# A mixture-of-experts stage inside a four-layer kernel: half of the second expert matrix multiplied undivided, GpSimd left with row moves alone, routing's waits reordered

## The chip, the cores and the metric

The kernel runs on one core of a Trainium2 chip. The metric is the device time of one execution in microseconds (us), as the median of several runs.

## The reference, cut to what matters

Four layers are applied to x (625 rows of 256): a relational graph layer, a mixture of experts, a graph attention layer and a slice attention. The change lies in the second one and in the few microseconds on either side of it.

```python
B, S, D, H, E, K = (8, 256, 256, 1024, 8, 2)
gate_scores = x @ Wg.T + bg
topk_scores, topk_idx = top_k(gate_scores, 2); topk_probs = softmax(topk_scores)
combine = sum(topk_probs[..., None] * one_hot(topk_idx, 8), axis=-2)
for e in range(8):
    h = relu(x @ W1[e].T + b1[e])      # 256 -> 1024
    y = h @ W2[e].T + b2[e]            # 1024 -> 256
    out = out + combine[..., e:e + 1] * y
```

Here each of the 625 rows is sent to its two best experts only, and the results are added to the layer's input (the residual). All of it is float32.

## The kernel before, in words

**The rows in tiles.** Routing counts on the chip how many rows each expert gets and gives every (row, expert) pair a place in one of MT = 17 tiles of 128 rows: one tile for each of the 8 experts, and 9 more for what doesn't fit, whose expert is known only at run time. For each tile t the kernel loads the two matrices of its expert (w1 and w2, 1 MB each, by SyncE's DMA queue), gathers the tile's rows (an indirect DMA of GpSimd, `gather`), multiplies, scales by the probabilities, and adds the result to the rows of `acc` in HBM (an indirect DMA with an add, `scatter`). When all scatters have landed, `acc` is loaded back into X.

**Divided products.** A float32 product is made of three products of fp32r operands: each operand is divided into a high part (a rounded copy) and a low part (the rest), and `mm3` multiplies high by high, high by low and low by high. For the weights ScalarE makes the high parts (`high1`, `high2`: 2,048 columns each, in two pieces), and the low parts are raw minus high: VectorE takes the first 1,280 columns (`low1`, `low2`) and GpSimd the other 768 (its own `low1`, `low2`). The low parts take the place of the raw ones in memory.

**The loop over tiles**, written out by hand for each engine, in order:

- TensorE: `hidden(t)` (12 products of 512 columns), `turn_rows(t+1)` (2 transposes), `outputs(t-1)` (24 products of 256 columns), `turn_hidden_rows(t)` (8 transposes).
- VectorE: `hidden_low_rows(t-1)`, `low1(t+1)`, `bias(t)`, `rows_low(t+1)`, `low2(t)`.
- ScalarE: `hidden_high(t-1)`, `high1(t+1)`, `rows_high(t+1)`, `high2(t)`, `scale(t-1)`. The scaled result `ys` has one buffer, so `scale` waits until the scatter before has landed.
- GpSimd: `low1(t+1)`, `gather(t+3)`, `low2(t)`, `scatter(t-1)`. `hidden` and `outputs` wait for both engines' low parts.
- SyncE: w1 of tile t after `hidden(t-3)`, then w2 of tile t after `outputs(t-3)` (three slots).

**Around it.** The last chunk's normalisation ends while TensorE runs 20 idle products (`keep_clock`, WARM second_norm; each is two records in the trace). Then come the chunk's transposes, its gate scores, some 20 small steps on VectorE, the products "slots" that turn one-hot matrices Q and Rt into the list of rows (`gidx`), the transposes of the combined probabilities, the products "probs", and 5 products with b2 whose result VectorE adds to X. Only then X is stored to `acc`, and only then TensorE starts `turn_rows(0)`. S.route counts routing's steps. After the experts, GpSimd converts the matrix C, TensorE turns it, runs 18 idle products, and ScalarE and VectorE normalise X for the third layer.

Of the kernel before, what the change touches and what calls it, by code (L numbers as in the profile page):

```python
# [6 lines left out]
P = 128  # L7
# [63 lines left out]
LOW_DVE = 1280  # L71
# [5 lines left out]
WARM = dict(second_norm=20, third_norm=18, last_norm=24,  # L77
# [16 lines left out]
def layout(nc):  # L94
# [92 lines left out]
    W1, W2 = [P, KD, HID], [P, HB, DIM]  # L187
    T.w1h, T.w1l, T.w1raw, T.w2h, T.w2l, T.w2raw = [], [], [], [], [], []

    def both(name, shape, high, low, raw):  # L190
        high.append(put(name + "h", shape, F32R))
        pos = at.pos
        low.append(put(name + "l", shape, F32R))
        at.pos = pos
        raw.append(put(name + "raw", shape, F32))

    at.pos = w_pos
    both("w1s0", W1, T.w1h, T.w1l, T.w1raw)
# [12 lines left out]
    assert at.pos <= a_pos, (at.pos, a_pos)
# [197 lines left out]
gap topf pick picks less slot0 whole sum0 sum1 sum2 sum3 base slot1 slot pslot at2 ati lane tile atf here Q there  # L409
# [39 lines left out]
def load_everything(sp, nc, S, T, D, rows, acc, b1rows, out):  # L449
# [50 lines left out]
    sp.wait_ge(S.c_step, TYPES - 1)  # L500
    matrix1(1, 1)
    matrix2(1, 1)
    sp.wait_ge(S.b1r_out, 16)
    sp.dma_start(T.b2[:, :], D.L0_ffn_b2).then_inc(S.b1r_out, 16)
    sp.dma_start(T.b1[:, :, :].rearrange("p e h -> p (e h)"),
                 b1rows.rearrange("b n -> (b n)").partition_broadcast(P)).then_inc(S.b1_in, 16)
    matrix1(2, 2)
# [51 lines left out]
def pool_program(pool, nc, S, T, rows, acc):  # L559
# [49 lines left out]
    def low1(t):  # L609
        pool.wait_ge(S.w1_high, 2 * t + 2)  # L610
        w = T.w1raw[t % SLOTS][:, :, :].rearrange("p k h -> p (k h)")[:, LOW_DVE:]
        nc.gpsimd.tensor_tensor(T.w1l[t % SLOTS][:, :, :].rearrange("p k h -> p (k h)")[:, LOW_DVE:], w,  # L612
                                T.w1h[t % SLOTS][:, :, :].rearrange("p k h -> p (k h)")[:, LOW_DVE:].bitcast(F32),
                                ALU.subtract).then_inc(S.w1_low2, 1)

    def low2(t):
        pool.wait_ge(S.w2_high, 2 * t + 2)
        w = T.w2raw[t % SLOTS][:, :, :].rearrange("p b o -> p (b o)")[:, LOW_DVE:]
        nc.gpsimd.tensor_tensor(T.w2l[t % SLOTS][:, :, :].rearrange("p b o -> p (b o)")[:, LOW_DVE:], w,
                                T.w2h[t % SLOTS][:, :, :].rearrange("p b o -> p (b o)")[:, LOW_DVE:].bitcast(F32),  # L620
                                ALU.subtract).then_inc(S.w2_low2, 1)

# [6 lines left out]
    def scatter(t):  # L629
        pool.wait_ge(S.y_scaled, t + 1)  # L630
        if t:
            pool.wait_ge(S.scattered, 16 * t)
        nc.gpsimd.indirect_dma_start(acc[:, :], bass.IndirectOffsetOnAxis(ap=T.sidx[:, t:t + 1], axis=0),  # L633
                                     T.ys[:, :], None, compute_op=ALU.add).then_inc(S.scattered, 16)

    low1(0)
# [61 lines left out]
def act_program(act, nc, S, T, D, R):  # L698
# [165 lines left out]
    def part(t, c0, c1):  # L864
        return t.rearrange("p a b -> p (a b)")[:, c0:c1]

    def high1(t):
        act.wait_ge(w1_in(S, t), arrived1(t))
        for c0, c1 in ((0, LOW_DVE), (LOW_DVE, KD * HID)):
            A.activation(part(T.w1h[t % SLOTS][:, :, :], c0, c1), part(T.w1raw[t % SLOTS][:, :, :], c0, c1),  # L870
                         ACT.Copy).then_inc(S.w1_high, 1)

    def high2(t):
        act.wait_ge(w2_in(S, t), arrived(t))
        for c0, c1 in ((0, LOW_DVE), (LOW_DVE, HB * DIM)):
            A.activation(part(T.w2h[t % SLOTS][:, :, :], c0, c1), part(T.w2raw[t % SLOTS][:, :, :], c0, c1),
                         ACT.Copy).then_inc(S.w2_high, 1)
# [22 lines left out]
    def hidden_high(t):  # L900
        act.wait_ge(S.h_turned, t + 1)
        A.activation(T.hh[:, :], R.flat[:, 1024:2048], ACT.Relu).then_inc(S.hh_ready, 1)

    def scale(t):
        act.wait_ge(S.y_done, t + 1)
        if t:
            act.wait_ge(S.scattered, 16 * t)
        else:
            act.wait_ge(S.route, routed("share"))
        A.activation(T.ys[:, :], R.banks[:, 4 + t % 2, 0:DIM], ACT.Identity,  # L910
# [3 lines left out]
    A.activation(T.gp[:, 1, :], T.gp[:, 0, :], ACT.Exp).then_inc(S.route_act, 1)  # L914
    act.wait_ge(S.route_pe, routed_pe("combT"))
    act.wait_ge(S.out_done, 2 * CH)
    A.activation(T.combT[:, 0:4 * P], R.flat[0:EXPERTS, 1536:1536 + 4 * P], ACT.Copy)
    A.activation(T.combT[:, 4 * P:], R.flat[0:EXPERTS, 1024:1024 + P], ACT.Copy).then_inc(S.route_act, 1)
    high2(0)
    high1(1)  # L920
    rows_high(0)
    rows_high(1)
    for t in range(MT):
        if t:
            hidden_high(t - 1)
            if t + 1 < MT:
                high1(t + 1)
                rows_high(t + 1)
            high2(t)
            scale(t - 1)  # L930
    hidden_high(MT - 1)
    scale(MT - 1)

    for c in range(CH):
# [3 lines left out]
        A.activation(T.CT[:, c, :], R.flat[:, 1024 * (c % 2):1024 * (c % 2) + NP], ACT.Copy).then_inc(S.ct_ready, 1)  # L938
    ln(1, 2)
# [100 lines left out]
def pe_program(pe, nc, S, T, R):  # L1040
# [179 lines left out]
    gate_scores(last)  # L1220

# [951 lines left out]
```

## Time and profile before

| | |
|---|---|
| median of 3 runs | 583.93 us (583.52, 583.93, 589.01) |
| profiled execution | 588.72 us, of which the span of the core 586.8 us |
| TensorE, VectorE, ScalarE, GpSimd busy | 480.5, 424.1, 332.2, 205.0 us |
| mean granted TensorE clock | 0.939 of full speed |
| moved by DMA | 55.88 MB, 95 GB/s in the mean |

The span is the time from the core's first instruction to its last; 1.9 us lie around it. GpSimd has the smallest share of busy time over the whole span, but nearly all of it is in the stage of the experts.

### The profile page before, as it was taken

The numbers are of one execution on the slowest core, as the hardware profiler recorded it, in microseconds if no ns is written. First come the engines' busy times: TensorE is split into PE (matmuls) and PEld (weight loads), VectorE is DVE, ScalarE is ACT, GpSimd is POOL, SyncE is SP. The second block draws the span as 40 slices with busy tenths as digits, with TensorE's granted clock in tenths as the row PEclk, the third lists the DMA queues.
The fourth block names the chain that finished last, engine by engine and source line by source line (L and its number), as shares of the span: only waits on it lengthen the run. The fifth ranks groups of instructions, "written<-read, shape, count | busy, mean of one in ns | idle before, by whom it ended". The sixth has DMA issues, their size and how long they took to land.

```text
span 586.8 us, 7741 instructions
## 1 busy us (share of the span) xinstructions
PE 480.5 (82%) x2605; PEld 370.0 (63%) x2605; DVE 424.1 (72%) x772; ACT 332.2 (57%) x617; POOL 205.0 (35%) x144
## 2 busy tenths in 40 slices
PE   1699999898899999577888788786567677889998
PEld 1456555466667888556777677675466544568866
DVE  7999999995553457435899899998226999554741
ACT  1687899996446755133756656654144867624320
POOL 6000000001000000023999999997240666820200
PEclk9999999999999999857999999998778678999999
DMA  7012100000013100693788888982170000000001
GB/s 222 1 36 72 38 1 2 1 1 3 1 38 117 47 11 18 225 382 128 263 244 291 266 254 289 268 252 61 19 205 1 1 0 2 1 1 1 1 1 44
DMA packets 38275, 55.88 MB, mean 95 GB/s; under 512 B 3613, under 2 KB 32570, under 8 KB 38106
## 3 DMA queue, kind: packets, MB, share of 16 engines
q1 hardware_dynamic: 34312, 50.26, 25.5%
q0 software_dynamic: 3264, 4.46, 4.4%
q10 hardware_dynamic: 658, 0.64, 0.3%
q8 instruction: 23, 0.38, 0.3%
q14 instruction: 18, 0.15, 0.1%
HBM read 51.00 MB, written 4.34 MB: 94 GB/s over the span
## 4 chain that ended last, share of the span: by engine, by line
PE 43%; DVE 18%; POOL 18%; issue 11%; ACT 7%; DMA 2%; DVEq 1%; SPq 0%; POOLq 0%; ACTq 0%
PE PS L1121 12%; POOL acc L633 5%; PE PS L1385 4%; PE PS L1043 4%; PE PS L1044 4%; PE PS L1045 4%; PE PS L1050 3%; PE PS L1088 3%; POOL pr L679 3%; DVE A L1621 2%; DVE ko L1614 2%; ACT off L722 2%; DMA acc<-ys,sidx 2%; PE PS L1524 1%; POOL w1s2l L612 1%
## 5 line engine op out<-in xcount | busy, mean ns | idle before, releaser
L1121 PE MATMUL PS<-z,Ar 128*128 128x512 f32 x400 | 104.9, 407 | 1.7 <-ACT Ar L751 1.7
L1121 PEld LDWEIGHTS PS<-z,Ar 128*128 128x128 f32 x400 | 74.4, 188 | 19.1 <-ACT Ar L751 2.1
L751 ACT ACTIVATE Ar<-A 128x640 fp32r<-128x640 int16 x80 | 58.2, 732 | 19.2 <-PE PS L1121 14.7
L1621 DVE TENSOR_TENSOR A<-A,PS 128x480 f32 x81 | 52.4, 647 | 3.9 <-PE PS L1088 2.9
L1088 PE MATMUL PS<-ko,oh 128*128 128x480 f16 x162 | 46.9, 378 | 8.8 <-DVE ko L1614 4.8
L679 POOL TENSOR_TENSOR pr<-em,CT 128x640 f32<-128x640 f32 x20 | 38.1, 1908 | 39.1 <-DVE em L1997 39.1
L626 POOL DMA_INDIRECT xg<-rows,gidx x17 | 30.9, 1816 | 50.7 <-DVE sfill L1868 47.9
L1614 DVE TENSOR_SCALAR ko<-iota,eT 128x480 f16<-128x480 f16 x162 | 47.8, 337 | 0.0
L722 ACT ACTIVATE off<-iotap,eT 128x128 f16<-128x128 f16 x135 | 47.2, 388 | 0.0
L633 POOL DMA_INDIRECT acc<-ys,sidx x17 | 42.9, 2524 | 11.9 <-ACT ys L910 9.4
L584 POOL MEMSET before<- 128x128 f16 x1 | 0.2, 209 | 124.9 <-DVEq L1707 124.9
L1043 PE MATMUL PS<-wh,xTh 128*128 128x512 f32 x80 | 35.8, 448 | 5.2 <-DVE z L1659 3.8
L1659 DVE TENSOR_TENSOR z<-PS,z 128x512 fp32r<-128x512 f32 x40 | 27.4, 687 | 16.4 <-ACT z L744 16.3
L910 ACT ACTIVATE ys<-PS,share 128x256 f32<-128x256 f32 x17 | 8.1, 474 | 55.1 <-DMA acc<-ys,sidx 42.5
L744 ACT ACTIVATE z<-PS 128x512 fp32r<-128x512 f32 x40 | 23.8, 596 | 27.2 <-PE PS L1045 26.9
L612 POOL TENSOR_TENSOR w1s0l<-w1s0raw,w1s0h 128x768 fp32r<-128x768 f32 x6 | 13.7, 2290 | 62.0 <-ACT w1s0h L870 62.0
L984 ACT ACTIVATE ex<-mt,ed 128x640 f32<-128x640 f32 x40 | 30.7, 821 | 7.5 <-DVE ed L1989 7.4
L1997 DVE TENSOR_TENSOR em<-ex 128x640 f32<-128x640 f32 x20 | 30.1, 1509 | 3.8 <-ACT ex L984 3.7
L1045 PE MATMUL PS<-wh,xTl 128*128 128x512 f32 x80 | 31.8, 397 | 0.0
L1044 PE MATMUL PS<-wl,xTh 128*128 128x512 f32 x80 | 31.7, 396 | 0.0
L1088 PEld LDWEIGHTS PS<-ko,oh 128*128 128x128 f16 x162 | 10.1, 98 | 33.3 <-ACT oh L728 20.0
L728 ACT ACTIVATE oh<-off 128x256 f16<-128x256 f16 (+1 forms) x81 | 30.2, 373 | 1.5 <-PE PS L1088 0.6
(363 smaller groups left out, 1317.4 us busy)
## 6 DMA issues: line engine op xcount, KB each, us to landing
w1s0raw<-in_w1T SPq DMA_DIRECT2D x6, 1024.0 KB, 7.8
w2s0raw<-in_w2T SPq DMA_DIRECT2D x6, 1024.0 KB, 6.5
w1s1raw<-in_w1T SPq DMA_DIRECT2D x6, 1024.0 KB, 8.0
w2s1raw<-in_w2T SPq DMA_DIRECT2D x6, 1024.0 KB, 6.5
w1s2raw<-in_w1T SPq DMA_DIRECT2D x5, 1024.0 KB, 8.2
w2s2raw<-in_w2T SPq DMA_DIRECT2D x5, 1024.0 KB, 6.3
raw<-in_L_gnn_W SPq DMA_DIRECT2D x16, 256.0 KB, 3.5
b<-b1rows SPq DMA_DIRECT2D x1, 4096.0 KB, 16.3
```

The costliest lines, as they stand in the source:

```text
L626: nc.gpsimd.indirect_dma_start(T.xg[:, t, :], None, rows[:, :], bass.IndirectOffsetOnAxis(ap=T.gidx[:, t:t + 1], axis=0)).then_inc(xg_in(S ...
L633: nc.gpsimd.indirect_dma_start(acc[:, :], bass.IndirectOffsetOnAxis(ap=T.sidx[:, t:t + 1], axis=0), T.ys[:, :], None, compute_op=ALU.add). ...
L679: nc.gpsimd.tensor_tensor(T.pr[:, j % EM_RING, :], T.em[:, j % EM_RING, :], T.CT[:, j % CH, :], ALU.mult).then_inc(S.pr_ready, 1)
L722: ins = A.activation(T.off[:, b % 2, j, :], T.iotap[:, :], ACT.Abs, bias=T.eT[:, 0, j, bass.ds(g, 1)], scale=-1.0)
L751: A.activation(T.Ar[:, j % ARING, :, :], T.A[:, :, r, c * P:(c + 1) * P], ACT.Copy).then_inc(S.a_ready, 1)
L1043: nc.tensor.matmul(o, lh, rh, start=start, stop=False, **kw)
L1044: nc.tensor.matmul(o, lh, rl, start=False, stop=False, **kw)
L1045: return nc.tensor.matmul(o, ll, rh, start=False, stop=stop, **kw)
L1088: mm = nc.tensor.matmul(R.banks[:, b, 0:CH * KEYS], T.oh[:, b, j, :], T.ko[:, b, j, :], start=(j == 0), stop=(j == TILES - 1))
L1121: mm = nc.tensor.matmul(R.banks[:, bank, :], T.Ar[:, j % ARING, s, :], T.z[:, s, r, :, :].rearrange("p a d -> p (a d)"), start=(r == 0 and ...
L1614: ins = V.tensor_scalar(T.ko[:, b, j, :], keys, key[:, j, bass.ds(g, 1)], None, ALU.is_equal)
L1621: V.tensor_tensor(window, window, R.banks[:, b, 0:CH * KEYS].rearrange("p (c r d) -> p c r d", c=CH, r=TYPES), ALU.add).then_inc(S.added, 1)
```

## The change

- `SPLIT = 4`: of w2's eight blocks of 128 rows the first four stay divided (12 products of 256 columns), the other four are multiplied as plain float32, from the raw matrix (`w2raw`) and an undivided copy of the hidden rows (`hf`). `high2`, `low2` and `hidden_low_rows` shrink to half. `outputs` becomes `outputs_whole` and `outputs_split`, with `turn_hidden_rows(t)` between them.
- GpSimd has no `low1` and `low2` any more; VectorE does all of the low parts, w1's in two pieces of 1,024 columns. `hidden` is ordered so that the low parts come in late. `hh`, `hl`, `hf` and `ys` have two buffers each.
- X is stored to `acc` chunk by chunk before routing; the products with b2 and their adds to X are moved behind the last tile and behind the load of X from `acc`.
- b1 is loaded in two pieces (experts 0 and 1, then the other six), and the order of the loads is w1(1), b1 first piece, w1(2), w2(1), b2, b1 second piece, w2(2).
- Q is made in two halves after Rt, and the slots products wait for each half. WARM: second_norm 20 to 8; new ones: 5 after the last gate scores, 18 after the ranks, 6 after the slots.
- After the experts, ScalarE does the third normalisation's root behind 3 of the 5 copies of C instead of behind all.

```diff
-LOW_DVE = 1280
+SPLIT = 4
-WARM = dict(second_norm=20, third_norm=18, last_norm=24,
+WARM = dict(second_norm=8, scores=5, ranks=18, slots=6, third_norm=18, last_norm=24,
...
         sp.dma_start(rows[c * P:(c + 1) * P, :], T.xn[:, c, :]).then_inc(S.rows_out, 16)
+        sp.dma_start(acc[c * P:(c + 1) * P, :], T.X[:, c, :]).then_inc(S.acc_in, 16)
...
     matrix1(1, 1)
+    bias1(0, 2)
+    matrix1(2, 2)
     matrix2(1, 1)
     sp.dma_start(T.b2[:, :], D.L0_ffn_b2).then_inc(S.b1r_out, 16)
+    bias1(2, EXPERTS)
     matrix2(2, 2)
-    sp.wait_ge(S.route, routed("b2b"))
-    sp.dma_start(acc[0:NP, :].rearrange("(c p) d -> p c d", p=P), T.X[:, :, :]).then_inc(S.acc_in, 16)
...
-    pool.wait_ge(S.acc_in, 32)
+    pool.wait_ge(S.acc_in, 16 + 16 * CH)
     for t in range(MT):
-        if t + 1 < MT:
-            low1(t + 1)
         if t + SLOTS < MT:
             gather(t + SLOTS)
-        low2(t)
         if t:
             scatter(t - 1)
...
-        A.activation(T.hh[:, :], R.flat[:, 1024:2048], ACT.Relu).then_inc(S.hh_ready, 1)
+        A.activation(T.hh[t % 2][:, :], R.flat[:, 1024:1024 + SPLIT * P], ACT.Relu).then_inc(S.hh_ready, 1)
+        A.activation(T.hf[t % 2][:, :], R.flat[:, 1024 + SPLIT * P:1024 + HID], ACT.Relu).then_inc(S.hf_ready, 1)
...
-        if t:
-            act.wait_ge(S.scattered, 16 * t)
+        if t >= 2:
+            act.wait_ge(S.scattered, 16 * (t - 1))
...
+    high2(0)
     act.wait_ge(S.route_pe, routed_pe("combT"))
...
     for t in range(MT):
+        if t + 1 < MT:
+            high1(t + 1)
+            rows_high(t + 1)
+        hidden_high(t)
         if t:
             scale(t - 1)
+        if t + 1 < MT:
+            high2(t + 1)
...
+    def outputs_whole(t):
+        pe.wait_ge(w2_in(S, t), arrived(t))
+        pe.wait_ge(S.hf_ready, t + 1)
+        if t >= 2:
             pe.wait_ge(S.y_scaled, t - 1)
+        for b in range(SPLIT, HB):
+            nc.tensor.matmul(R.banks[:, 4 + t % 2, 0:DIM], T.hf[t % 2][:, (b - SPLIT) * P:(b - SPLIT + 1) * P],
+                             T.w2raw[t % SLOTS][:, b, :], start=(b == SPLIT), stop=False)
...
         if t:
-            outputs(t - 1)
+            outputs_whole(t - 1)
         turn_hidden_rows(t)
+        if t:
+            outputs_split(t - 1)
+    outputs_whole(MT - 1)
+    outputs_split(MT - 1)
+    pe.wait_ge(S.b1r_out, 32)
+    pe.wait_ge(S.h_biased, MT)
+    for c in range(CH):
+        o = c * DIM if c < 4 else 3584
+        mm = nc.tensor.matmul(R.flat[:, o:o + DIM], T.combT[:, c * P:(c + 1) * P], T.b2[:, :], start=True, stop=True)
...
     def low1(t):
+        for k in range(KD):
+            dve.wait_ge(S.w1_high, 2 * t + k + 1)
+            V.tensor_tensor(T.w1l[t % SLOTS][:, k, :], T.w1raw[t % SLOTS][:, k, :], T.w1h[t % SLOTS][:, k, :].bitcast(F32),
+                            ALU.subtract).then_inc(S.w1_low, 1)
...
     rows_low(0)
     low1(1)
+    low2(0)
+    dve.wait_ge(S.route_pe, routed_pe("probs"))
...
+    for t in range(MT):
         bias(t)
         if t + 1 < MT:
             rows_low(t + 1)
+        if t and t + 1 < MT:
+            low1(t + 1)
+        hidden_low_rows(t)
+        if t + 1 < MT:
+            low2(t + 1)
```

## Rows read from the trace of the kernel before

**Rows 1.** Busy time by stretch: start:end, length, each engine (instructions), clock, DMA share, GB/s.
```profile
0.00:240.00 240.00, 209.68 (x952) 148.25 (x953) 180.40 (x436) 162.20 (x376) 13.01 (x36) 1.00 0.12 37
...
240.00:270.00 30.00, 17.35 (x81) 14.02 (x80) 14.31 (x51) 6.78 (x10) 4.83 (x4) 0.59 0.85 319
...
320.00:340.00 20.00, 16.88 (x115) 14.91 (x115) 18.21 (x14) 11.96 (x16) 19.31 (x10) 1.00 0.87 275
```
**Rows 2.** Chain that ended last, one tile: start, us, what.
```profile
310.59 2.65 POOL acc L633
...
317.33 1.83 POOL w2s2l L619
...
319.34 2.66 POOL acc L633
```
**Rows 3.** Timeline, one tile on TensorE, and GpSimd beside it.
```profile
321.47 2.38 POOL L612 TENSOR_TENSOR w1s1l<-w1s1raw,w1s1h 128x768 fp32r<-128x768 f32 x1
...
323.95 0.47 PE L1043 MATMUL PS<-w1s1h,xgh 128*128 128x512 f32 x1 [0.70 <-issue]
...
326.79 0.38 PE L1261 MATMUL PS<-ident,xg 128*128 128x128 f32 x2
...
328.04 0.35 PE L1043 MATMUL PS<-w2s0h,hh 128*128 128x256 f32 x1 [0.87 <-POOL w2s0l L619]
...
330.99 1.04 PE L1298 MATMUL PS<-ident,hs 128*128 128x128 f32 x8
```
**Rows 4.** Timeline of TensorE's weight loads in the last stage: undivided float32 products.
```profile
575.08 8.51 PEld L1524 LDWEIGHTS PS<-M,swT 128*128 128x128 f32 x40
```
**Rows 5.** Timeline of VectorE: a bias, then one operation beside GpSimd and without.
```profile
320.45 1.21 DVE L1928 TENSOR_TENSOR hs<-PS,b 128x1024 f32<-128x1024 f32 x1
...
321.91 3.29 DVE L1785 TENSOR_TENSOR w2s0l<-w2s0raw,w2s0h 128x1280 fp32r<-128x1280 f32 x1
...
404.98 1.47 DVE L1785 TENSOR_TENSOR w2s0l<-w2s0raw,w2s0h 128x1280 fp32r<-128x1280 f32 x1
```
**Rows 6.** Timeline of ScalarE: both pieces of one matrix's high part.
```profile
326.29 2.00 ACT L870 ACTIVATE w1s2h<-w1s2raw 128x1280 fp32r<-128x1280 f32 x2
```
**Rows 7.** DMA issues: count, KB each, median us from issue to landing, whole span.
```profile
w1s0raw<-in_w1T SPq DMA_DIRECT2D x6, 1024.0 KB, 7.8
...
acc<-ys,sidx POOLq DMA_INDIRECT x17, 4.9
```
**Rows 8.** The same for issues within 241 to 263 us.
```profile
w2s2raw<-in_w2T SPq DMA_DIRECT2D x1, 1024.0 KB, 23.1
xg<-rows,gidx POOLq DMA_INDIRECT x3, 6.5
```
**Rows 9.** Busy time of a stretch in which the weight loads alone were queued (columns of Rows 1).
```profile
258.00:262.00 4.00, 4.00 (x12) 3.27 (x12) 0.35 (x2) 3.26 (x4) 0.00 (x0) 0.50 1.02 355
```
**Rows 10.** Timeline from the idle products to the first expert product.
```profile
237.18 4.55 PEld L1050 LDWEIGHTS PS<-ident 128*128 128x128 f32 x40
...
238.94 0.41 DVE L1797 TENSOR_SCALAR xn<-X,mv,rstd 128x256 f32<-128x256 f32 x1
...
249.45 1.49 DVE L1860 TENSOR_TENSOR Q<-iotaf,atf 128x1280 fp32r<-128x1280 f32 x1
...
254.07 1.17 POOL L626 DMA_INDIRECT xg<-rows,gidx  x1 [47.92 <-DVE sfill L1868]
...
258.58 4.63 PE L1253 MATMUL PS<-b,combT 8*128 8x256 f32 x10
...
266.68 0.77 PE L1043 MATMUL PS<-w1s0h,xgh 128*128 128x512 f32 x1 [2.85 <-DVE xgl L1912]
```
**Rows 11.** Timeline: the bias of tiles 1 and 16, and the load of X.
```profile
278.22 1.22 DVE L1928 TENSOR_TENSOR hs<-PS,b 128x1024 f32<-128x1024 f32 x1
...
410.36 1.22 DVE L1928 TENSOR_TENSOR hs<-PS,b 128x1024 f32<-128x1024 f32 x1 [2.17 <-PE PS L1045]
...
425.58 0.37 SPq L521 DMA_DIRECT2D X<-acc  x1
```

More of the change, by code:

```diff
@@ L408 @@
 ROUTE = [f"{n}{c}" for c in range(CH) for n in ("gate", "top", "index")] + """
-gap topf pick picks less slot0 whole sum0 sum1 sum2 sum3 base slot1 slot pslot at2 ati lane tile atf here Q there
+gap topf pick picks less slot0 whole sum0 sum1 sum2 sum3 base slot1 slot pslot at2 ati lane tile atf here there Q0 Q1
 gidx fill0 fill1 sidx onemore prob0 prob1 combs probh comb probl Rp0 Rp1 over eof eo sharehigh share b2a b2b
@@ L1238, in pe_program @@
     mm.then_inc(S.route_pe, 1)
+    keep_clock(WARM["slots"], 0)
     pe.wait_ge(S.route, routed("comb"))
@@ new lines, in hidden @@
+        for k in range(KD):
+            pe.wait_ge(S.w1_low, 2 * t + k + 1)
+            for n, half in enumerate(halves):
+                nc.tensor.matmul(R.banks[:, n, :], T.xgh[:, x, k, :], T.w1l[w][:, k, half], start=False, stop=False)
+        pe.wait_ge(S.xgl_ready, t + 1)
+        for k in range(KD):
+            for n, half in enumerate(halves):
+                mm = nc.tensor.matmul(R.banks[:, n, :], T.xgl[:, x, k, :], T.w1h[w][:, k, half], start=False,
+                                      stop=(k == KD - 1))
@@ L1286, in outputs, with outputs_split @@
+    def outputs_split(t):
+        pe.wait_ge(S.w2_low, t + 1)
+        pe.wait_ge(S.hl_ready, t + 1)
+        for b in range(SPLIT):
             h = slice(b * P, (b + 1) * P)
-            mm = mm3(R.banks[:, 4 + t % 2, 0:DIM], T.hh[:, h], T.hl[:, h], T.w2h[t % SLOTS][:, b, :],
-                     T.w2l[t % SLOTS][:, b, :], start=(b == 0), stop=(b == HB - 1))
+            mm = mm3(R.banks[:, 4 + t % 2, 0:DIM], T.hh[t % 2][:, h], T.hl[t % 2][:, h], T.w2h[t % SLOTS][:, b, :],
+                     T.w2l[t % SLOTS][:, b, :], start=False, stop=(b == SPLIT - 1))
@@ L1931, in hidden_low_rows @@
         dve.wait_ge(S.hh_ready, t + 1)
-        V.scalar_tensor_tensor(T.hl[:, :], R.flat[:, 1024:2048], 0.0, T.hh[:, :].bitcast(F32),
+        V.scalar_tensor_tensor(T.hl[t % 2][:, :], R.flat[:, 1024:1024 + SPLIT * P], 0.0, T.hh[t % 2][:, :].bitcast(F32),
                                ALU.max, ALU.subtract).then_inc(S.hl_ready, 1)
-    low2(0)
     rows_low(0)
     low1(1)
-    bias(0)
-    rows_low(1)
-    for t in range(1, MT):
-        hidden_low_rows(t - 1)
-        if t + 1 < MT:
-            low1(t + 1)
+    low2(0)
+    dve.wait_ge(S.route_pe, routed_pe("probs"))
+    V.tensor_copy(T.sfill[:, 0, :], R.flat[:, 3584:3584 + MTE]).then_inc(S.route, 1)
+    dve.wait_ge(S.route, routed("sharehigh"))
+    V.tensor_tensor(T.share[:, :], R.flat[:, 3584 + MTE:3584 + 2 * MTE], T.sfill[:, 0, :], ALU.add).then_inc(S.route, 1)
+    for t in range(MT):
         bias(t)
@@ L1946, in dve_program @@
             rows_low(t + 1)
-        low2(t)
-    hidden_low_rows(MT - 1)
+        if t and t + 1 < MT:
[3 more added lines that the diff above has]
+            low2(t + 1)
     dve.wait_ge(S.route, routed("eo"))
```

174 lines of the change are left out of this document (69 added, 105 removed).

## The prediction

> **What bounds the kernel now.** I first read the busy times by stretch [rows 1]. Up to 240 us the change touches nothing. From 240 to 270 us no engine is full and the clock is down to 0.59: that is routing, a chain of small steps. From about 272 to 425 us the experts run, and there GpSimd is busy 19.31 of 20 us, VectorE 18.21, TensorE 16.88, ScalarE 11.96, with DMA at 0.87. Two engines are nearly full, so the next view is the chain that ended last [rows 2]: within the stage it stays on GpSimd, one scatter following the other after 319.34 - 310.59 = 8.75 us, through two low parts, a gather and the scatter itself. The timeline says the same for TensorE [rows 3]: hidden starts at 323.95 after a pause put down to "issue", but GpSimd's low part of that very tile ended at 321.47 + 2.38 = 323.85; outputs starts at 328.04, named as released by GpSimd. So both of TensorE's pauses in a tile are GpSimd's. From the bias of tile 1 to that of tile 16 it is 410.36 - 278.22 = 132.1 us, 8.81 per tile [rows 11].
>
> **The loop after the change, engine by engine (at full clock).**
>
> TensorE: by the starts in [rows 3], hidden takes 326.79 - 323.95 = 2.84 us; outputs with 24 products takes 330.99 - 328.04 = 2.95, 0.12 each; eight transposes take 1.04 with a tail of 0.13, so 0.91, and two take 0.23. An undivided product of 256 columns is two records; 40 weight loads take 8.51 us [rows 4], 0.213 each, so 0.43 a product. The new outputs are 4 x 0.43 + 12 x 0.12 = 1.71 + 1.44 = 3.15, against 2.95: TensorE gets 0.2 us more to do per tile, not less. The sum is 2.84 + 0.23 + 1.71 + 0.91 + 1.44 = 7.13 us. The pages have a rule against this edit. The Trainium skill (FP8 and Floating Point Precision, TensorE Precision Notes) says that a true FP32 product takes four passes through the array; three reduced ones would then be the cheaper form. The trace agrees: 0.43 against 3 x 0.12 = 0.36. This is paid only if TensorE is the bound.
>
> VectorE: the 1,280-column low part takes 1.47 us with GpSimd quiet and 3.29 beside it [rows 5]. In the slow case GpSimd's L612 ran until 323.85, 1.94 us of the overlap; 3.29 - 1.94 = 1.35 is nearly the quiet time, so the subtraction on GpSimd held VectorE up wholly, and the gather that followed it didn't. New sum: bias 1.21, rows_low about 0.4, three pieces of 1,024 columns at 1.47 x 0.8 = 1.18 each, the halved hidden_low_rows about 0.65: 5.8 us.
>
> ScalarE: 2,048 columns of high part take 2.00 us [rows 6]; now 3,072 columns, 3.0, plus rows 0.4, the hidden rows in two pieces about 1.15, and scale 0.5: 5.0 us.
>
> GpSimd: the scatter's 2.65 [rows 2] and at most as much again for the gather, 5.3. A scatter lands 4.9 us after its issue [rows 7] and the next waits for that; with two ys buffers ScalarE no longer does. The gather is issued meanwhile. About 5.3 us.
>
> DMA: a tile moves 2.1 MB of weights and 0.26 MB of rows. Where weight loads alone were queued, the share was 1.02 at 355 GB/s [rows 9]: 2.36 MB take 6.6 us. From the other side, 0.87 of 8.75 us were busy [rows 1]: 7.6 us, if packet time doesn't shrink when the queue is never empty. I take the first, since the row is the one with a full queue, and keep the second as a rival.
>
> So TensorE is the bound. With 0.15 us for the hand-overs of its five parts I take **7.3 us per tile** (7.1 to 7.7). The waits that the new order adds have their work ahead of them: turn_hidden_rows(t) waits for the bias (1.21) behind turn_rows and outputs_whole (1.94), so 0.7 us of cover; outputs_split finds its low parts made a tile earlier; the low parts of w1(t+1) are ready about 4.2 us after hidden(t), and hidden(t+1) first uses them some 5.3 us after it. Fifteen tiles: 132.1 - 109.5 = **22.6 us less**.
>
> The weights' turn: w1(t) is queued on SyncE behind w2(t-1), which waits for outputs of t-4; in the new order that ends 4.4 us after hidden(t-3). Landing after L us, two high pieces (2.0) and rows_high (0.4) must be done before hidden(t), which starts 3 periods less 2.84 after hidden(t-3) ended. So the period is at least (4.8 + L + 2.4 + 2.84)/3; at L = 7.8 [rows 7] that is 5.9 us, no bound.
>
> **The start** [rows 10]. The 20 idle products hold TensorE until 241.73, while xn is ready at 239.35. With 8 they end at 239.0: 2.2 us less. Q's 1.49 us is halved, and Rt no longer stands between: the slots products start 0.7 us earlier, and with a full clock they end up to 1.6 earlier; I take 1.1. The new idle products (5, 18, 6) are 1.1, 4.1 and 1.4 us at the pitch of 4.55/20; the waits that they fill are about 1.7, 5 and 1.9 us. The first gather goes from 254.07 to 250.8, lands 6.5 us later [rows 8], at 257.3, and with its two transposes and the copy (0.7 and 0.4) hidden(0) starts at 258.5 instead of 266.68: the products with b2 (4.63), the adds to X, low2(0) and the wait for VectorE are off that path. TensorE has idled before it, so I leave hidden(0) at half clock, 5.5 us, to 264.0. VectorE is queued behind high1(1) of ScalarE (258.5 + 2.0, then 1.2 and 1.2 and the share) until about 263.3, so it is in time. Then bias 1.3, transposes 0.9, hidden(1) 2.84: the bias of tile 1 starts at 269.1, against 278.22: **9.1 us less**. The first piece of b1 is a megabyte behind one matrix and w2(1) stands behind 3 MB, under 12 us at 355 GB/s, both early. Five stores of X to acc add some 0.4 us of issue each to SyncE's queue, in its waits for the normalisation, except the last, which delays the loads behind it by 0.4 us; nobody waits for these.
>
> **The end** [rows 11]. From the last bias to the load of X it is 15.2 us now. After: outputs_whole(15) and transposes 2.8, outputs_split(15) 1.4, tile 16's own outputs 3.2, scale 0.5 = 7.9; scatter 15 is issued at about 4.9 and holds scatter 16 until 9 or 10, which lands some 4 later: 13.0 us, **2.2 us less**. Moved here are the b2 products (10 x 0.213 = 2.1 us on an idle TensorE, under the last scatter) and VectorE's adds to X (1.6 us, after the load). These are hidden by GpSimd's conversion of C, TensorE's transposes and the 18 idle products behind them, which is also why the earlier root on ScalarE brings nothing: the idle products stay in front of the turn of xn. Without that cover the adds would cost 1.6 us.
>
> **Sum:** -9.1 - 22.6 - 2.2 = -33.9 us. On the profiled execution's 588.72 us that is 554.8; against the median of 583.93 it is **550 us**. That execution is 4.8 us above the median, near the slowest of the three runs, so a new median may also fall anywhere in such a band. A difference under 1% is about what a measurement of this kernel can't tell from no change.
>
> **The rivals.**
> 1. Weights arrive too slowly: the 7.6 us of packet time per tile [rows 1] is a floor. Against it stands the full queue's rate [rows 9]; for it, that two indirect DMAs share the engines. Period 7.6: 15 x 0.3 = 4.5 us back, 554.5; if loads also queue up and the period becomes 8.1, 562.
> 2. The start gains little: the clock falls after all between routing's steps (it was 0.59 in this stretch), the 18 idle products then take 8 us instead of 4.1 and stand in front of the slots products, some 3 us late, and the first gather lands later behind b1's pieces, another 3: 556.
> 3. Slower: GpSimd's row moves block VectorE as its subtractions did. Place: the low parts; VectorE's 5.8 plus 4.7 to 5.3 of moves give a period up to 11. The start and end gains of 11.3 us are used up at 8.81 + 11.3/15 = 9.56 us, that is, when 3.8 us of moves per tile hit VectorE. At 10.5 it is 15 x 1.7 - 11.3 = +14: 598. Against it: the 1.35 us worked out from [rows 5]. The rule in the Trainium skill (SBUF — State Buffer, Who interferes with whom) is that a VectorE instruction with two SBUF inputs and a GpSimd instruction that reads SBUF exclude each other for a whole instruction, while writing descriptors for row moves isn't hit, which it marks as inferred. The 3.29 us row agrees with its first half, and by its second half this rival is nothing.
> 4. It doesn't do what it says: the stage isn't GpSimd's but is set by the landing of weights through the slots, as the late one of 23.1 us [rows 8] shows can happen. By the formula above L = 23.1 gives a period of 11.0, and L must exceed 16.4 to keep today's. That load stood behind 7 MB; in the loop at most 2 MB are queued. At L = 16.4 only start and end are left: 573.
>
> **How the numbers follow.** Forecast 0.60 (545 to 554), rival 1 0.19, rival 2 0.12, rival 4 0.03, rival 3 0.03, and 0.03 for something that leaves it within 1%. Ends: with a period of 7.1 and a full clock in hidden(0), 15 x 0.2 + 2.6 less, 544.5; on the other side rival 1 with part of rival 2, 561. Range 544 to 561. Faster by over 1%: 0.94; within 1%: 0.03; slower: 0.03.
>
> **What the new profile would show.** GpSimd busy about half of a stretch in the loop; VectorE's 1,024-column low parts at 1.2 us each, beside gathers too; TensorE without pauses between hidden and outputs, over 95% busy at clock 1.00; biases 7.3 us apart; the first gather at about 251 us; the first expert product at 258.5. It is wrong if TensorE pauses before hidden or outputs_whole for a DMA (rival 1), if the slots products start at half clock behind idle products (rival 2), or if low parts take over 2 us (rival 3).

## The result, and the profile after

The changed kernel takes 557.95 us (median of 4 runs, 557.89 to 560.88), the kernel before 585.46 (4 runs, 583.52 to 589.01): a ratio of 0.9519, 95% interval 0.9463 to 0.9576. (Ratios and intervals, here and below, are taken over all runs and differ by up to 0.3% from the quotients of the medians.) The profiled execution takes 557.90 us with a span of 556.2, against 588.72 and 586.8. Where the 30.6 us of span went, by the marks of [rows 11]:

| | before | after | change | forecast |
|---|---|---|---|---|
| bias of tile 1 | 278.22 | 270.75 | -7.5 | -9.1 |
| tile 1 to tile 16 | 132.1 | 107.2 | -24.9 | -22.6 |
| last bias to the load of X | 15.2 | 12.85 | -2.4 | -2.2 |
| load of X to the end | 161.2 | 165.4 | +4.2 | 0 |

The page, slices of the whole span (one character is 13.9 us; the expert stage is slices 20 to 28):

```profile
POOL 6000000000100000002224444423404768600200
PEclk9999999999999999997999999999696688999999
DMA  7011200000010401069599999982800000000001
```

The busy times by stretch, columns as in [rows 1]:

```profile
240.00:270.00 30.00, 20.88 (x137) 17.51 (x138) 16.57 (x58) 8.68 (x14) 4.98 (x5) 0.89 0.95 346
256.00:258.00 2.00, 0.00 (x0) 0.00 (x0) 0.00 (x0) 0.00 (x0) 0.00 (x0) 0.74 1.27 436
258.00:260.00 2.00, 0.65 (x2) 0.29 (x2) 0.00 (x0) 0.00 (x0) 0.00 (x0) 0.50 0.97 416
...
300.00:320.00 20.00, 20.00 (x123) 17.73 (x122) 15.93 (x17) 12.23 (x19) 8.32 (x6) 1.00 1.02 325
320.00:340.00 20.00, 19.73 (x118) 16.96 (x117) 15.36 (x18) 14.32 (x21) 9.81 (x6) 1.00 1.01 331
```

In [rows 1] GpSimd stood at 19.31 of 20 us and TensorE at 16.88. Now it is 9.81 and 19.73, and DMA has gone from 0.87 to 1.01: two resources are full, TensorE and the DMA engines.

The chain that ended last, one tile (start, us, what), the answer to [rows 2]:

```profile
288.55 0.93 PE PS L1263 x4
289.48 0.91 PE PS L1267 x4
290.39 0.91 PE PS L1271 x4
291.30 0.22 PE PS L1251 x2
291.52 1.73 PE PS L1281 x8
293.25 0.87 PE PS L1301 x8
294.12 0.12 PE PS L1033
...
324.73 9.67 DMA w1s2raw<-in_w1T
...
360.57 10.50 DMA w1s1raw<-in_w1T
```

In this tile no scatter and no GpSimd line is left: hidden 2.75, two transposes 0.22, the undivided half 1.73, eight transposes 0.87, twelve products of 0.12. The next tile's hidden starts at 295.55, 7.00 us after this one's. Each part starts where the last one ends. The chain leaves TensorE twice in the loop, both times for a first matrix that landed 9.67 and 10.50 us after its issue.

VectorE and GpSimd beside one another, from their timelines (answers to [rows 5] and [rows 2]):

```profile
304.05 1.23 DVE L1794 TENSOR_TENSOR w2s0l<-w2s0raw,w2s0h 128x1024 fp32r<-128x1024 f32 x1 [1.26 <-ACT w2s0h L868]
305.34 1.23 DVE L1930 TENSOR_TENSOR hs<-PS,b 128x1024 f32<-128x1024 f32 x1
306.49 0.41 DVE L1915 TENSOR_TENSOR xgl<-PS,xgh 128x256 fp32r<-128x256 f32 x1
306.82 2.35 DVE L1789 TENSOR_TENSOR w1s1l<-w1s1raw,w1s1h 128x1024 fp32r<-128x1024 f32 x2
```
```profile
305.34 1.59 POOL L634 DMA_INDIRECT acc<-ys,sidx  x1 [3.44 <-DMA acc<-ys,sidx]
307.24 1.65 POOL L627 DMA_INDIRECT xg<-rows,gidx  x1 [0.30 <-issue]
```

Two low parts take 2.35 us with a gather issued in their middle; one of 1,280 columns took 3.29 beside a subtraction. The scatter's issue takes 1.59 instead of 2.65, and GpSimd then waits for the landing of the scatter before. The start, on TensorE's timeline (answer to [rows 10]):

```profile
259.35 0.69 PE L1251 MATMUL PS<-ident,xg 128*128 128x128 f32 x2 [4.95 <-DMA xg<-rows,gidx]
260.51 2.07 PE L1263 MATMUL PS<-w1s0h,xgh 128*128 128x512 f32 x4 [0.47 <-ACT xgh L888]
262.38 1.73 PE L1267 MATMUL PS<-w1s0l,xgh 128*128 128x512 f32 x4
263.95 1.09 PE L1271 MATMUL PS<-w1s0h,xgl 128*128 128x512 f32 x4
```

The bias of tile 16 begins at 377.94, the load of X at 390.79.

### The profile page after: what moved, and what is told of

It reads as the page before. It is cut to its first block, busy times and chain, and to the rows that moved or that the text cites. A ratio compares the mean times of both kernels' runs of the same rounds, so it can differ in the third digit from the quotient of the medians.

```text
span 556.2 us, 7646 instructions
## 1 busy us (share of the span) xinstructions
PE 476.0 (86%) x2571; PEld 366.4 (66%) x2571; DVE 388.7 (70%) x790; ACT 320.0 (58%) x617; POOL 120.0 (22%) x110
## 4 chain that ended last, share of the span: by engine, by line
PE 51%; DVE 18%; issue 8%; ACT 8%; DMA 7%; POOL 5%; DVEq 1%; SPq 1%; POOLq 0%; ACTq 0%
PE PS L1111 12%; PE PS L1033 4%; POOL pr L676 4%; PE PS L1035 4%; PE PS L1034 4%; PE PS L1281 4%; PE PS L1078 3%; PE PS L1396 3%; PE PS L1040 3%; ACT off L719 2%; DVE A L1632 2%; PE PS L1301 2%; PE PS L1271 2%; DVE ko L1625 2%; PE PS L1267 2%
## 5 line engine op out<-in xcount | busy, mean ns | idle before, releaser
L627 POOL DMA_INDIRECT xg<-rows,gidx x17 | 23.4, 1379 | 122.3 <-DVE sfill L1879 108.0
L676 POOL TENSOR_TENSOR pr<-em,CT 128x640 f32<-128x640 f32 x20 | 39.4, 1979 | 38.1 <-DVE em L2006 36.8
L634 POOL DMA_INDIRECT acc<-ys,sidx x17 | 27.6, 1622 | 72.5 <-DMA acc<-ys,sidx 60.3
L1386 PE MATMUL PS<-ident,pr 128*128 128x128 f32 x100 | 17.5, 319 | 18.9 <-POOL pr L676 18.9
L2006 DVE TENSOR_TENSOR em<-ex 128x640 f32<-128x640 f32 x20 | 32.0, 1606 | 1.5 <-ACT ex L974 1.4
L1386 PEld LDWEIGHTS PS<-ident,pr 128*128 128x128 f32 x100 | 13.4, 164 | 23.6 <-POOL pr L676 21.8
L1396 PE MATMUL PS<-pT,hp 128*65 128x320 f32 x80 | 27.4, 501 | 0.1
```

The lines of the kernel that those rows point to most:

```text
L676: nc.gpsimd.tensor_tensor(T.pr[:, j % EM_RING, :], T.em[:, j % EM_RING, :], T.CT[:, j % CH, :], ALU.mult).then_inc(S.pr_ready, 1)
L1396: mm = nc.tensor.matmul(R.banks[0:HD1 + 1, 4 + half, 0:HALF], T.hp[:, s, h, :], T.pT[:, h % 2, s, half * HALF:(half + 1) * HALF], start=(s ...
L2006: V.tensor_tensor(T.em[:, j % EM_RING, :], T.ex[:, j % EX_RING, 0, :], T.ex[:, j % EX_RING, 1, :], ALU.max).then_inc(S.em_ready, 1)
```

## The experiments

Ratios are to the kernel before, timed on the same chip (587.34 us beside runs 1, 4, 5 and 6, 587.36 beside runs 2, 3, 7 and 8, 587.48 beside runs 9 to 12). The edits are shown shortened, not as they stand in the files. "Marks" are the bias of tile 1, the mean spacing of the 15 biases behind it, and the load of X, of the profiled run.

**1. GpSimd's relief alone.** The kernel before, its two subtractions moved to VectorE:

```
-LOW_DVE = 1280                # GpSimd: low1(t + 1), low2(t) removed
+LOW_DVE = 1024                # VectorE: both pieces of each matrix
```

> The kernel before with one part of the change alone: VectorE makes all low parts, in pieces of 1,024 columns, and GpSimd subtracts nothing. Nothing is undivided, routing is as it was. My theory (GpSimd was the bound and held VectorE up): VectorE then has 1.2 + 0.4 + 1.2 + 4 x 1.15 = 7.4 us a tile, TensorE 6.9; biases 7.3 to 7.6 us apart instead of 8.81, so 18 to 22 us less than the kernel before. Rival (what the loop gained comes from the undivided half, because the elementwise work is the bound): at least 8.3 us a tile and less than 8 us gained.

573.81 us, ratio 0.9747 (0.9708 to 0.9787). Marks 279.60, 7.70, 410.74. The relief by itself brings less than half of the gain: 13.5 us, where 18 to 22 were expected, with 7.70 us a tile where 7.3 to 7.6 were. The chain of this run shows what came next:

```profile
306.44 6.11 DMA acc<-ys,sidx
...
312.63 0.49 ACT ys L906
...
313.39 8.68 DMA acc<-ys,sidx
...
322.14 0.49 ACT ys L906
...
322.90 5.54 DMA acc<-ys,sidx
```

A scatter must land (5.5 to 8.7 us) before ScalarE may write the one buffer ys, which is what the next scatter sends. GpSimd is idle in it; the loop is now a chain of landings.

**2. The same with two ys buffers.**

```
-T.ys = put("ys", [P, DIM], F32)     act.wait_ge(S.scattered, 16 * t)
+T.ys = put("ys", [P, 2, DIM], F32)  act.wait_ge(S.scattered, 16 * (t - 1))
```

> The run dve_alone (the kernel before, VectorE makes all low parts) with a second buffer for ys as in the change. In dve_alone the biases are 7.1 to 9.3 us apart and the chain runs from scatter to scatter: ScalarE waits for the landing of the scatter before (5.5 to 8.7 us), scales, and the next scatter starts. My theory: with that wait gone TensorE and VectorE (7.1 us) are the bound, biases 7.1 to 7.3 us apart, 6 to 9 us faster than dve_alone, near 566 us. Rival (the weights' DMA makes the spread): no gain, spacing still 7.7 in the mean.

568.92 us, ratio 0.9699 (0.9641 to 0.9757). Marks 280.15, 7.38, 405.04; nine of the spacings are 7.13 to 7.15. Against run 1 that is 5.6 us less span and 4.9 us less time in the median, just under what was expected (6 to 9); the two ratio intervals overlap, so the times alone don't show it. The waits do: in run 1 ScalarE waits 26.4 us for scatters to land, in 11 waits (285 to 375 us), and here not once. With these two edits alone the loop takes 110.7 us instead of 132.1: 21.5 of the change's 24.9. The second profile of the change (run 9) has 110.3, so the undivided half and the new order together add between 0.4 and 3.4 us to the loop's gain.

**3. The change with one ys buffer.**

```
-T.ys[:, t % 2, :]                   act.wait_ge(S.scattered, 16 * (t - 1))
+T.ys[:, 0, :]                       act.wait_ge(S.scattered, 16 * t)
```

> The changed kernel with one ys buffer: scale(t) waits for the landing of scatter t-1, as before the change. My theory: the scatters land 6.7 us after issue now that the DMA engines are full, so scale, hand-over and landing make 7.5 to 8 us a tile: 6 to 12 us slower than the changed kernel. Rival (the hidden rows and the second y bank cover it): under 2 us slower.

566.83 us, ratio 0.9650 (0.9597 to 0.9703). Marks 270.52, 7.95, 402.81. The same wait from the other side: 8.9 us above the change's 557.95, 9.8 above its 557.08 of run 9. Its waits show it (waiter, releaser, us in total, times, longest; 285 to 375 us):

```profile
ACT ys L902 <- DMA acc<-ys,sidx: 19.0, 11, 2.4
```

**4. GpSimd subtracts again**, in the changed order: w1's second 1,024 columns and 512 of w2.

```
+def low1(t): pool.wait_ge(S.w1_high, 2 * t + 2); nc.gpsimd.tensor_tensor(w1l[1] <- w1raw[1] - w1h[1])
+def low2(t): pool.wait_ge(S.w2_high, t + 1);     nc.gpsimd.tensor_tensor(w2l[2:4] <- w2raw[2:4] - w2h[2:4])
-VectorE: the same two pieces
```

> The changed kernel with GpSimd's subtractions given back: 1,024 columns of w1 and 512 of w2 in every tile, as many as before; everything else stays. My theory: GpSimd's 3.7 us of subtractions plus scatter, gather and their hand-overs are again 8.5 to 9 us a tile, and total time goes up by 20 to 28 us over the changed kernel. Rival (the new order, two buffers and the undivided half made the gain, GpSimd has slack now that its scatter is not waited for): under 7.5 us a tile and less than 5 us more.

567.60 us, ratio 0.9652 (0.9609 to 0.9694). Marks 270.81, 7.87, 401.76, most spacings 7.72 to 7.74. The groups of instructions, 285 to 375 us (busy us, mean ns), GpSimd and then VectorE:

```profile
L644 POOL DMA_INDIRECT acc<-ys,sidx x12 | 21.9, 1825 | 3.0 <-issue 1.9 <-DMA acc<-ys,sidx 1.1
L626 POOL TENSOR_TENSOR w1s2l<-w1s2raw,w1s2h 128x1024 fp32r<-128x1024 f32 x4 | 11.8, 2951 | 0.0
...
L1804 DVE TENSOR_TENSOR w1s2l<-w1s2raw,w1s2h 128x1024 fp32r<-128x1024 f32 x4 | 14.4, 3596 | 0.0
L1809 DVE TENSOR_TENSOR w2s1l<-w2s1raw,w2s1h 128x512 fp32r<-128x512 f32 x4 | 8.9, 2229 | 0.0
```

VectorE's 1,024 columns take 3.60 us instead of 1.18, its 512 take 2.23; it is busy 89.21 of the 90 us, GpSimd 84.96. The chain that ended last between 300 and 320 us stays on VectorE, not on GpSimd:

```profile
299.23 2.23 DVE w2s2l L1809
301.46 1.14 DVE hs L1945
302.60 0.33 DVE xgl L1930
302.93 3.51 DVE w1s0l L1804
```

So in the changed order GpSimd's subtractions do their harm by blocking VectorE; GpSimd's own queue is nearly as full. The price was a third to a half of what I expected (9.7 us against 20 to 28). I had expected GpSimd at 8.5 to 9 us a tile, with the scatter carried at 2.65 us; in this order it takes 1.83, and the tile takes 7.72.

**5. Less is divided.** SPLIT = 2 instead of 4: six of the eight blocks of the second matrix undivided.

```
-SPLIT = 4
+SPLIT = 2     # and hidden_low_rows also waits for hf_ready
```

> The changed kernel with only two of w2's eight blocks divided and six multiplied undivided (SPLIT 2; the second hidden piece's low part waits for ScalarE's copy too). My theory (TensorE is the bound, and an undivided product costs 0.43 us against 0.36 for three): 2 x 0.07 = 0.13 us more a tile, 2 us slower in all, within 1%. Rival (the vector engines' share of the split sets the pace): 0.6 us a tile less, about 8 us faster.

558.32 us, ratio 0.9485 (0.9446 to 0.9524). Marks 270.52, 7.47, 395.71. The shortest spacings rise from 7.00 to 7.13 to 7.15: two more blocks undivided cost TensorE 2 x (0.43 - 3 x 0.12) = 0.14 us, and the whole tile takes that much longer, while VectorE has less to do (59.72 us busy between 285 and 375 us, against 70.25 in the change). The total doesn't move beyond the intervals, as expected; the rival's 8 us gain is ruled out. TensorE is the bound in the undisturbed tiles.

**6. The first matrix is loaded first.** w1(t) is queued ahead of w2(t-1).

```
+for t in range(SLOTS, MT + 1):
+    if t < MT:    sp.wait_ge(S.h_done, t - SLOTS + 1); matrix1(t, e)
+    if t > SLOTS: sp.wait_ge(S.y_done, t - SLOTS);     matrix2(t - 1, expert(t - 1))
```

> The changed kernel with SyncE's queue in the order in which slots come free: w1 of tile t+1 (after hidden(t-2)) stands before w2 of tile t (after the outputs of t-3) instead of behind it. In the profile of the changed kernel the biases are 7.0 us apart for six tiles and then 7.15 to 7.7, with TensorE pausing for the low parts of a w1 that landed 9 to 10 us after its issue. My theory (latency of w1 in its queue place): w1 is issued some 4.5 us earlier, all biases are 7.0 to 7.05 us apart, about 2 us less in all. Rival (bandwidth: the DMA engines are full at 328 GB/s): no change, the pauses stay or move to w2.

555.95 us, ratio 0.9458 (0.9416 to 0.9501). Marks 271.32, 7.07, 390.29. ScalarE no longer waits for w1 (14.6 us in 11 waits between 275 and 375 in the change); its waits for w2 stay as they were (2.6 us in 3, against 2.5 in 4). The profile is of its fastest run (553.79). The load of X comes 0.5 us earlier. Beside the 557.08 of run 9 its own ratio overlaps; no gain is shown.

**7. The old idle products.**

```
-second_norm=8, scores=5, ranks=18, slots=6
+second_norm=20, scores=0, ranks=0, slots=0
```

> The changed kernel with the idle products as before: 20 in the second normalisation, none after the scores, the ranks and the slots. My theory: xn's transposes 2.2 us later, the clock down from about 245 us so that the slots products take 2.3 us instead of 1.5, first gather issued 3 us later (254 instead of 250.9); but that gather waits for the DMA queue (8.4 us now), which is emptier by then, so it lands only 1 to 2.5 us later, and total is 1 to 3 us slower. Rival (all of the 3 us arrives at the first bias): 3 us or more.

560.00 us, ratio 0.9540 (0.9476 to 0.9603). Marks 273.49, 7.28, 395.38. The slots products take 2.32 us at a clock of 0.50, the first gather is issued at 253.93 instead of 250.94, and the bias of tile 1 comes 2.7 us later. In the median it is 2 us, which the intervals can't tell from nothing.

**8. The long bias load behind the second matrix.** b1's 3 MB are queued after w2(2), and both wait until the rows' indices are ready.

```
-bias1(2, EXPERTS)
+sp.wait_ge(S.route, routed("gidx"))
 matrix2(2, 2)
+bias1(2, EXPERTS)
```

> The changed kernel with the second piece of b1 (3 MB) and w2 of tile 2 held back until the list of rows is made, w2 before b1. In the changed kernel the first gather lands 8.4 us after its issue and TensorE idles 5 us for it, its clock falling at 257 us. My theory (the gather's packets stand among those of b1 and w2): landing in 3 to 4.5 us, first product at about 256 instead of 260.5, total 4 to 6 us faster. Rival (the indirect DMA's own latency): lands in 6.5 us or more, under 2 us gained; or b1's second piece comes too late for tile 2 and gives it back.

558.18 us, ratio 0.9505 (0.9454 to 0.9556). Marks 269.87, 7.34, 393.05. This released the loads at 250.6 to 251.0, the very moment of the gather's issue (250.85), and so kept them beside it: it landed after 7.4 us instead of 8.4. An edit that didn't separate what it meant to, and no gain in time.

**9. The change once more**, in the batch of the last runs.

> The changed kernel as it is, run again. Its first profiled execution took 165.4 us from the load of X to the end, while the kernel before and five variants took 161.2 to 163.2 in code that is the same. Theory (that stretch varies from execution to execution, with the phase of the clock and of VectorE against GpSimd): 161 to 163 this time; the biases again 7.0 us apart at first and up to 7.8 later, at other tiles than before. Rival (the change itself lengthens the stretch, by its adds to X): 165 again.

557.08 us (5 runs, 555.59 to 557.56; before: 11 runs, 586.83 to 589.73), ratio 0.9463 (0.9438 to 0.9488). Marks 270.56, 7.36, 393.85, span 555.3. Behind the load of X it takes 161.4 us, where the first profile of the same code took 165.4: the +4.2 of the table isn't a fixed cost of the change. The stretch from 60 to 98 us behind that load, first the change's profile, then this one's (columns as in [rows 1]):

```profile
450.80:488.80 38.00, 29.44 (x147) 18.08 (x146) 23.62 (x33) 22.77 (x34) 26.18 (x15) 0.91 0.00 1
```
```profile
453.90:491.90 38.00, 31.53 (x174) 20.64 (x173) 25.28 (x47) 23.48 (x35) 25.13 (x15) 0.96 0.01 1
```

Of the fourteen profiles of this record, eight stand at 0.96 in this stretch, with 160.1 to 161.8 us behind the load (160.1 is run 12, which has fewer idle products there), and six at 0.91, with 162.7 to 165.4. The three with the old code around the experts (the kernel before, runs 1 and 2) are all at 0.96; of the eleven with the changed code, five are. What decides which it is stays open, and so does whether the change makes the longer form more frequent.

**10. Half the traffic of w2.** From tile 3 on only the divided half is loaded; the undivided products multiply rows that an earlier tile left, so this kernel only measures the traffic.

```
+if t >= SLOTS:
+    sp.dma_start(T.w2raw[t % SLOTS][:, 0:SPLIT, :], w[:, 0:SPLIT, :]).then_inc(w2_in(S, t), 16)
+    return
```

> The changed kernel, which from tile 3 on loads only the half of w2 that is divided, so that tiles 3 to 16 multiply stale rows in the undivided half: 0.5 MB less per tile, everything else as it was. Theory (the single spacings of 7.2 to 7.9 us come from DMA engines that are full at 328 to 336 GB/s): all biases 7.0 to 7.1 us apart, 2 to 5 us less than the changed kernel. Rival (they come from the order of waits in ScalarE's and SyncE's queues): they stay.

553.24 us, ratio 0.9406 (0.9374 to 0.9439). Marks 271.01, 6.98, 388.51. The spacings, tile by tile from the first: 5.62, 6.58, 7.0, 7.01, 7.0, 7.0, 7.01, 7.12, 7.0, 6.99, 7.01, 7.0, 7.01, 7.0, 7.0, 7.0. In the change several are 7.25 to 7.76, and in its second profile 7.94 to 8.20. The stretch of 320 to 340 us:

```profile
320.00:340.00 20.00, 20.00 (x123) 17.75 (x122) 16.22 (x18) 13.24 (x21) 10.43 (x6) 1.00 0.83 258
```

With DMA at 0.83 every late tile is gone. The median is 3.8 us under run 9's, and the ratio intervals just touch. So the full DMA engines cost the change 107.2 - 104.7 = 2.5 us of its loop, and 110.3 - 104.7 = 5.6 in the second profile: 0.17 to 0.37 us a tile on top of TensorE's 7.00.

**11. Nothing queued beside the first gather.** w2(2) and the rest of b1 wait for its landing.

```
-bias1(2, EXPERTS)
+sp.wait_ge(S.xg0_in, 16)
 matrix2(2, 2)
+bias1(2, EXPERTS)
```

> The changed kernel with b1's second piece and w2 of tile 2 held back until the first gather has landed. In b1_late they were issued at the same instant as the gather, which still took 7.4 us. Theory (the gather shares the engines with what is queued): with only the 4 MB ahead of it, which are in by 254.6 us, it lands at 255 to 256, first product at 257 to 258 instead of 260.5, 2.5 to 3.5 us less at the first bias. Rival (fixed latency of an indirect DMA): landing at 258 again.

553.59 us, ratio 0.9407 (0.9360 to 0.9455). Marks 265.87, 7.33, 388.68. TensorE's timeline:

```profile
252.81 1.29 PE L1243 MATMUL PS<-Rp,Q 128*128 128x36 f32 x10
254.72 0.44 PE L1252 MATMUL PS<-ident,xg 128*128 128x128 f32 x2 [0.62 <-DMA xg<-rows,gidx]
255.63 2.08 PE L1264 MATMUL PS<-w1s0h,xgh 128*128 128x512 f32 x4 [0.47 <-ACT xgh L889]
```

Issued at 250.64, the rows are there at 254.7, after 4.1 us instead of 8.4, and 0.4 us after w2 of tile 1, which was queued before (issued at 241.8, landed after 12.5 us). The first expert product starts at 255.63 instead of 260.51, and the bias of tile 1 is 4.9 us earlier. Whether all of this reaches the end the medians don't say (3.5 us against run 9, the intervals overlap); the profiled loop took 109.9 us, between the 107.2 and 110.3 of the change's two profiles.

**12. The three together:** w1 first, nothing beside the first gather, and 6 idle products instead of 18 before X is turned.

```
-third_norm=18                # with the edits of runs 6 and 11
+third_norm=6
```

> w1_first, hold_b1 and 6 instead of 18 idle products in front of the turn of the third normalisation, together. In the changed kernel xn is ready at 402.0 us and its transposes start at 404.7, behind the idle products. Theory: 1 us by the queue's order, 3 by the gather, 2 by the idle products (from the load of X to the first of these transposes 11.7 instead of 13.9 us): 6 us faster than the changed kernel, about 552. Rival (the clock falls in the gap, or the stretch behind it moves the gain into the wait for GpSimd): 2 us of it missing.

550.99 us (6 runs, 547.82 to 553.92), ratio 0.9362 (0.9328 to 0.9395). The interval doesn't touch that of run 9: it beats both kernels, by 36.5 and 6.1 us. The profile is of its slowest run (553.92): marks 265.36, 7.48, 392.09. TensorE, at the end of the stage:

```profile
402.02 1.50 PE L1050 MATMUL PS<-ident 128*128 128x128 f32 x12
403.83 1.32 PE L1057 MATMUL PS<-ident,xn 128*128 128x128 f32 x10 [0.31 <-ACT CT L937]
```

The products that turn xn come 11.7 us after the load of X, against 13.8 in the change, where the idle ones ran from 400.55 to 404.57. Tile 3 took 10.67 us in it: its w2, issued at 269.19, landed after 11.2 us, and TensorE waited for what hung on it. Run 11 pushes b1's 3 MB into the same stretch, but there w2 of tile 3 landed after 6.4 us and the tile took 7.10; what comes on top here is w1 of tile 4, queued in front of that w2 (it landed after 12.2 us). So the two edits seem to harm each other at this tile; that rests on one profile of each. A smaller loss than the gain in front of it, but a loss; b1 in pieces wasn't tried.

## Why the prediction held

Forecast 550.0 (544 to 561), measured 557.95. The mechanism of the likeliest case came out, but the time lies outside the 545 to 554 that I gave for it, 8 us above the forecast; it is inside the range only because the range also covered the rivals. Of the 8 us, 4.8 are the base and 4.2 the stretch behind the load of X, which had no term; the account by terms is below.

*GpSimd was the bound, and the loop is TensorE's afterwards.* Right. Run 1 shows the first, runs 5 and 10 the second. Forecast 7.3 us a tile = 7.13 + 0.15 for the hand-overs; measured 7.15 and 7.36, which agrees in part by luck, for it is another sum: 7.00, hand-overs of nothing, and 0.15 to 0.36 for weights that come late. The 0.13 too much in TensorE's sum is the hidden part (2.84 forecast, 2.75 in the chain) and the transposes (0.91 against 0.87): in [rows 3] hidden stood behind a pause, and its first product held TensorE 0.30 us where each of the next held it 0.23.

*The undivided half is paid for only when TensorE is the bound.* Here it is, and the four blocks take 1.73 us, where twelve divided products would take 1.44. What it buys wasn't isolated: the change with every block divided wasn't run. The nearest is run 2, every block divided but in the old order, with a floor of 7.13 to 7.15, at which TensorE's weight loads wait for VectorE's hs (6.7 us in 12 waits). The undivided half takes 1,024 columns of w2 and 512 of the hidden rows off VectorE and adds 0.29 to TensorE; together with the new order it moves the floor from 7.13 to 7.00, so it buys little at best. The Trainium skill (FP8 and Floating Point Precision, TensorE Precision Notes) says that a true FP32 product takes four passes. The trace agrees in direction, not in size: 0.43 against 0.36 is a ratio of 1.2, where four passes against three would by that count be 1.33 (an estimate). Run 5 shows the difference paid in full.

*VectorE 5.8 us, not blocked by row moves (rival 3).* Right: 5.9 by the timeline (1.23 + 1.23 + 0.41 + 2.35 + 0.68), 15.4 to 15.9 of 20 us. Run 4 shows that subtractions, not moves, are what blocks. Of the rule in the Trainium skill (SBUF — State Buffer, Who interferes with whom) the first half holds (3.60 us instead of 1.18). The second half holds for VectorE, which loses nothing; GpSimd's own issue gets longer all the same: behind the first of the stage, a gather's issue takes 0.94 to 1.00 us up to 287 us and 1.35 to 1.91 from 293 us on. Whether VectorE's subtraction beside it does this isn't shown: at 286.12 a gather of 0.98 us has 0.66 us of one beside it, and the DMA queue is fuller later. The scatter's issue stays at 1.57 to 1.63 us in the loop but for one, and takes 1.55 with VectorE idle.

*Two ys buffers, "ScalarE no longer waits".* I named this in half a sentence and gave it no term. It is worth 5.6 us of span from one side (run 2, not clear of noise in the medians) and 8.9 us of time from the other (run 3, clear of it): without it the relief of GpSimd alone ends at 574. The scatter's landing, 4.9 us in [rows 7], is 6.7 in the new loop; a chain through it is hidden only because scale(t) needs the landing of the scatter before the last, and not of the last.

*Weights arrive too slowly (rival 1).* Partly right. A floor of 7.6 us isn't there: 7.00 us were held at a share of 1.02. But the DMA engines are full, and the lateness of some tiles is theirs (run 10). Two of my terms were too small. The 6.6 us of DMA rested on [rows 9] as a stretch of weight loads alone, and that was misread. Its queues:

```profile
DMA packets 771, 1.42 MB, mean 355 GB/s; under 512 B 58, under 2 KB 547, under 8 KB 771
q1 hardware_dynamic: 639, 1.05, 72.7%
q0 software_dynamic: 132, 0.37, 29.2%
```

The gathers issued from 254.07 on were still landing, and q0 carried them: 0.37 of the 1.42 MB. At the 325 to 331 GB/s of the new loop 2.36 MB take 7.1 to 7.3 us (an estimate), a little more than TensorE's 7.00 and not 0.4 us less. And the formula for the weights' turn put L at 7.8 us and stopped at the high parts; in the chain w1 landed after 9.67 and 10.50 us, and its low parts (2.28 and 2.27 us) stood between it and TensorE too.

*The start.* Forecast -9.1, measured -7.5. The gather was issued where I had put it (250.94 for 250.8), hidden(0) began at half clock as forecast (the granted clock was 0.74 and then 0.50 while TensorE idled for the rows) and got its full clock back during its last products, so took 4.4 us and not 5.5. That is partly luck: in the profile of run 9 it took 5.2. What failed is "lands 6.5 us later": it took 8.4, behind b1's 3 MB and w2(2), which rival 2 had named as "another 3". Run 11 shows the cause, by removing it: 4.1 us. And from the first bias to the second it was 5.61 us, where 1.3 + 0.9 + 2.84 had been added up. The rest of rival 2 (a clock that falls before the slots products) didn't come: these take 1.47 us at full clock, where they took 2.32.

*The end.* Forecast -2.2, measured -2.4. The adds to X cost nothing, as their cover did hold: they ended at 397.0, xn was ready at 403.3, and its turn started behind the idle products at 404.6. That is 13.8 us after the load of X, and 13.2 in the profile of run 9, against 13.3 in the kernel before.

*The base.* The terms come to -33.9, the profiled pair shows -30.6: start +1.6, loop -2.3, end -0.2, and +4.2 behind the load of X, where run 9's profile has +0.2. By that profile the account is start +1.4, loop +0.8, end -0.1: the loop's better figure in the first profile is luck too. The other 4.8 us of the miss is the step from the profiled 588.72 to the median 583.93 of three runs. In 11 runs the kernel before has a median of 587.48. The profiled execution was the better base here: 1.2 us from that median, where 583.93 was 3.5 from it.

## What to carry to other kernels

When an engine is taken off the critical path, look for the single buffer behind it: the landing of a DMA through one buffer is the next chain, and the second buffer brought over a third of what the relief had brought (5.6 us of span on top of 14.7). Before a short DMA that everything waits for, hold back the large loads that nobody waits for yet. Where the profiled execution and a median of three differ by more than the terms of a forecast, take neither for certain: here the profile was the nearer.

## What the runs showed of the hardware

- The first indirect gather of 128 rows landed after 4.1 us (run 11) and 3.7 (run 12) with the rest of w1(2) and w2(1) still moving, after 7.4 us with w2(2) and 3 MB of b1 issued in the same moment as well (run 8), and after 8.4 in the change, where these were issued 3 to 4 us ahead.
- Full DMA engines don't always move the same. In the loop, at a share of 1.01 to 1.02, it was 325 to 331 GB/s, and 9,909 of 12,344 packets (300 to 360 us) were under 2 KB. Between 248 and 250 us of the same profile, at a share of 1.00, it was 414, and only 6 of 199 packets were under 2 KB. Whether the size of the packets or the mixture with row moves makes the difference wasn't tested:

```profile
DMA packets 199, 0.83 MB, mean 414 GB/s; under 512 B 6, under 2 KB 6, under 8 KB 190
```
- With both subtracting, a piece of 1,024 columns takes 3.60 us on VectorE and 2.95 on GpSimd; without GpSimd's VectorE does two such pieces in 2.35.
- The same kernel took 165.4 us behind the load of X in one execution and 161.4 in another, with the granted clock of one stretch at 0.91 and 0.96.
